# A low-rank adapter product on 64 of its 128 stationary columns, and what reads its result on 64 rows

### What does this kernel compute?

```python
def _L2_cond_ref(x, adapter_mapping, W, b, lora_As, lora_Bs):   # R = 16, SCALING = 2.0
    base_out = jnp.einsum('bti,oi->bto', x, W) + b
    A = lora_As[adapter_mapping]          # (8, 512, 16)
    Bm = lora_Bs[adapter_mapping]         # (8, 16, 512)
    lora_h = jnp.einsum('bti,bir->btr', x, A)
    lora_out = jnp.einsum('btr,bro->bto', lora_h, Bm)
    return base_out + lora_out * SCALING
...
x = x + _L0_ffn_ref(_L0_cond_ref(x, ...), ...)      # attention, then a quantised linear
x = x + _L1_ffn_ref(_L1_cond_ref(x, ...), ...)      # linear by id, then gated experts
x = x + _L2_ffn_ref(_L2_cond_ref(x, ...), ...)      # the adapter above, then router and experts
x = x + _L3_ffn_ref(_L3_cond_ref(x, ...), ...)
```

### What was edited?

`b_la` takes the 64 stationary columns of `la` that hold the adapters of batches 0 to 3 or 4 to 7, and writes rows 0 to 63 of the bank. `b_lora` on ScalarE and VectorE reads those 64 rows, takes the selecting column for the batch's place among its four, and writes rows 0 to 63 or 64 to 127 of `hb`. The products with `lbx` and `lbc` use these 64 rows of both operands. The moving sizes of all products are as before.

```diff
--- before.py
+++ after.py
@@ -422,6 +422,8 @@
         in_chunks = lambda bank: bank.rearrange("p (k n) -> p k n", k=KC)
         halves = lambda bank: bank.bitcast(BF16).rearrange("p (c n) -> p c n", c=2)
         slot = lambda b: b % INFLIGHT
+        HALF_P = P // 2
+        quad = lambda b: slice(b // 4 * HALF_P, (b // 4 + 1) * HALF_P)
 
         block = ctx.enter_context(nc.Block())
 
@@ -828,7 +830,7 @@
 
             def b_lora(b):
                 act.wait_ge(f.h_done, b + 1)
-                act.activation(hb[:, 0, :], up[:, 0:P], ACT.Copy, scale=sel2[:, b:b + 1]).then_inc(f.h_hi, 1)
+                act.activation(hb[quad(b), 0, :], up[0:HALF_P, 0:P], ACT.Copy, scale=sel2[0:HALF_P, b % 4:b % 4 + 1]).then_inc(f.h_hi, 1)
 
             def c_exp(b):
                 act.wait_ge(f.e2_bias, b + 1)
@@ -1326,8 +1328,8 @@
 
             def b_lora(b):
                 dve.wait_ge(f.h_hi, b + 1)
-                dve.scalar_tensor_tensor(out=hb[:, 1, :], in0=up[:, 0:P], scalar=sel2[:, b:b + 1],
-                                         in1=hb[:, 0, :].bitcast(F32), op0=ALU.mult, op1=ALU.subtract).then_inc(f.h_lo, 1)
+                dve.scalar_tensor_tensor(out=hb[quad(b), 1, :], in0=up[0:HALF_P, 0:P], scalar=sel2[0:HALF_P, b % 4:b % 4 + 1],
+                                         in1=hb[quad(b), 0, :].bitcast(F32), op0=ALU.mult, op1=ALU.subtract).then_inc(f.h_lo, 1)
 
             def c_logits(b):
 
@@ -1684,7 +1686,7 @@
                 if b == 0:
                     pe.wait_ge(f.low, part("la"))
                 pe.wait_ge(f.x2_lo, b + 1)
-                product(up[:, 0:P], lambda a, k: la[:, a, k, :], lambda a, k: xb[:, a, k, :], KC).then_inc(f.h_done, 1)
+                product(up[0:HALF_P, 0:P], lambda a, k: la[:, a, k, quad(b)], lambda a, k: xb[:, a, k, :], KC).then_inc(f.h_done, 1)
 
             def b_wx(b):
                 if b == 0:
@@ -1692,14 +1694,14 @@
 
                 pe.wait_ge(f.h_lo, b + 1)
                 product(up_t[:, 0:NX], lambda a, k: xb[:, a, k, :], lambda a, k: wx[:, a, k, :], KC, last=False)
-                product(up_t[:, 0:NX], lambda a, k: hb[:, a, :], lambda a, k: lbx[:, a, :], 1, first=False).then_inc(f.lx_done, 1)
+                product(up_t[:, 0:NX], lambda a, k: hb[quad(b), a, :], lambda a, k: lbx[quad(b), a, :], 1, first=False).then_inc(f.lx_done, 1)
 
             def c_wc(b):
                 if b == 0:
                     pe.wait_ge(f.low, part("ag"))
                 pe.wait_ge(f.res3, b)
                 product(dbank, lambda a, k: xb[:, a, k, :], lambda a, k: wc[:, a, k, :], KC, last=False)
-                product(dbank, lambda a, k: hb[:, a, :], lambda a, k: lbc[:, a, :], 1, first=False, last=False).then_inc(f.wc_done, 1)
+                product(dbank, lambda a, k: hb[quad(b), a, :], lambda a, k: lbc[quad(b), a, :], 1, first=False, last=False).then_inc(f.wc_done, 1)
 
             def c_mix(b):
                 if b == 0:
```

### What did one profiled run look like?

The page is one execution under the profiler, slowest core; times in us unless marked ns, Lnnn a source line. Parts: engine busy times, 40 slices in busy tenths (PEclk is TensorE's granted clock), DMA queues, the critical chain, the costliest instruction groups (busy, mean ns, idle before and its releaser), DMA issues.

```text
span 1502.8 us, 24249 instructions
## 1 busy us (share of the span) xinstructions
PE 1421.4 (95%) x8130; PEld 1202.7 (80%) x8130; DVE 1156.4 (77%) x2776; ACT 953.2 (63%) x2344; POOL 649.6 (43%) x725
## 2 busy tenths in 40 slices
PE   4899999999999999999999999999899898999997
PEld 4688888888888888888888888888777665788875
DVE  7878777888787778778878887788799666777742
ACT  5777777777777777777777777777666433232210
POOL 5544454645464536544654455464432132242210
PEclk9999999999999999999999999999999999999997
DMA  4310210111120102011211021011002252112000
GB/s 145 130 33 29 71 57 29 57 44 63 33 74 30 56 29 71 29 57 34 73 57 36 29 71 57 29 57 31 27 29 99 68 203 75 43 43 71 15 14 15
DMA packets 25500, 83.09 MB, mean 55 GB/s; under 512 B 7184, under 2 KB 8080, under 8 KB 21152
## 3 DMA queue, kind: packets, MB, share of 16 engines
q0 software_dynamic: 13600, 42.48, 8.9%
q1 hardware_dynamic: 11152, 38.90, 7.4%
q10 hardware_dynamic: 624, 0.15, 0.0%
HBM read 79.41 MB, written 2.10 MB: 54 GB/s over the span
## 4 chain that ended last, share of the span: by engine, by line
PE 73%; DVE 17%; issue 4%; ACT 3%; POOL 2%; DMA 0%; DVEq 0%; SPq 0%; POOLq 0%; ACTq 0%
PE M L1559 17%; PE O L1613 14%; PE S L1578 11%; PE M L1813 10%; PE S L1559 7%; PE T L1600 5%; DVE prob L1082 4%; DVE pT L1072 4%; PE T L1901 2%; PE T L1890 1%; PE S L1566 1%; PE T L1559 1%; POOL kv_raw L544 1%; PE T L1619 1%; PE T L1566 1%
## 5 line engine op out<-in xcount | busy, mean ns | idle before, releaser
L544 POOL DMA_INDIRECT kv_raw<-in_kv,rows x256 | 280.5, 1096 | 125.7 <-issue 63.3
L1082 DVE CUSTOM_DVE_ANT_0 prob<-S,mask,rms 128x640 f32<-128x640 f32 x256 | 225.6, 882 | 140.2 <-PE S L1578 138.4
L1578 PE MATMUL S<-kT,qT 128*128 128x320 f32 x1536 | 277.1, 316 | 6.0 <-DVE kT L1411 4.2
L1578 PEld LDWEIGHTS S<-kT,qT 128*128 128x128 f32 x1536 | 236.5, 189 | 42.6 <-issue 30.9
L697 ACT ACTIVATE pT<-T 128x512 fp32r<-128x512 f32 x320 | 188.6, 590 | 123.9 <-PE T L1600 123.3
L611 POOL TENSOR_TENSOR vc<-kv_raw,vc 128x512 fp32r<-128x512 f32 x64 | 82.4, 1287 | 390.6 <-ACT vc L869 390.6
L1613 PE MATMUL O<-pT,vc 128*128 128x512 f32 x768 | 242.1, 423 | 3.5 <-DVE pT L1072 3.0
L1072 DVE TENSOR_TENSOR pT<-T,pT 128x512 fp32r<-128x512 f32 x320 | 220.7, 690 | 28.7 <-ACT pT L697 27.2
L722 ACT ACTIVATE prob<-prob,nbias 128x640 f32<-128x640 f32 x256 | 211.8, 828 | 22.9 <-DVE nbias L1082 15.9
L1813 PE MATMUL M<-wq,xT 128*128 128x512 f32 x768 | 205.0, 414 | 17.8 <-DVE wq L1013 12.7
L1600 PE MATMUL T<-ident,prob 128*128 128x128 f32 x1280 | 192.7, 273 | 2.1 <-DVE prob L1096 2.1
(11 more groups left out here) (291 smaller groups left out, 2361.0 us busy)
## 6 DMA issues: line engine op xcount, KB each, us to landing
wq_raw<-in_wq SPq DMA_DIRECT2D x8, 1024.0 KB, 4.8
wo_raw<-in_wo SPq DMA_DIRECT2D x8, 1024.0 KB, 4.9
wkv_raw<-in_wkv SPq DMA_DIRECT2D x8, 512.0 KB, 3.3
kv_raw<-in_kv,rows POOLq DMA_INDIRECT x256, 3.0
w_raw<-in_w SPq DMA_DIRECT2D x2, 1024.0 KB, 6.4
res<-in_x SPq DMA_DIRECT2D x8, 256.0 KB, 3.1
we_raw<-in_we SPq DMA_DIRECT2D x2, 1024.0 KB, 7.6
out_x<-osb SPq DMA_DIRECT2D x8, 256.0 KB, 2.6
```

Of the source, the lines that this page charges most:

```text
L544: pool.indirect_dma_start(kv_raw[:, n.par, t, :], None, io["kv"], bass.IndirectOffsetOnAxis(ap=rows[:, n.c, t:t + 1], axis=0))\
L1082: dve.tensor_tensor_reduce(prob[:, n.par, h, :].rearrange("p (a k) -> p a k", a=2), S[:, h % 2, :, 0:HALF], mask[:, n.c, :].rearrange("p ( ...
L1578: ins = pe.matmul(S[:, h % 2, half, 0:HALF], qT[:, a, h * P:(h + 1) * P], kT[:, b, half * HALF:(half + 1) * HALF], start=(a == 0 and b == ...
```

### How fast was the old version?

| | us |
|---|---|
| median of 3 runs | 1501.78 |
| lowest, highest | 1501.39, 1502.65 |
| the profiled execution's own time | 1504.56 |
| its span in the trace | 1502.8 |
| mean granted clock of TensorE | 0.983 |
| PE busy | 1421.4 (95%) |
| DVE busy | 1156.4 (77%) |
| ACT busy | 953.2 (63%) |
| POOL busy | 649.6 (43%) |

### What did the forecast say?

The prediction took VectorE to set the middle batches' stretch between x2's second split and the next transpose, with TensorE savings paying only in the last two batches. Their 0.6 us gain gave 1501.2 us, no measurable change, range 1499.8 to 1502.8.

### Did it help?

| | before | after |
|---|---|---|
| median of 7 runs, us | 1502.65 | 1511.60 |
| lowest, highest | 1501.39, 1503.32 | 1507.27, 1514.12 |
| profiled execution's own time | 1504.56 | 1512.50 |
| its span | 1502.8 | 1510.7 |
| granted clock over the span | 0.983 | 0.977 |

A forecast was written before the change was run, and what follows sets the result against it.

The forecast's parts named there:

- The products with `hb` keep their stationary columns and moving sizes: nothing there.: Products with lbx and lbc: a load with 40 rows takes 184 ns, hardly less, so no gain was expected.
- The way to the slower side that the prediction named: Around the product with lbc, every batch: matmuls run out when the array is halved and restored, 3.2 us, 1505.0 us.
- What the product gives up becomes a longer wait, and the end does not move.: First adapter product, middle batches: TensorE already waits 0.29 us for VectorE's hb, so a shorter product gains nothing.
- Only in the last two batches can it pay, 0.3 us each.: First adapter product, last two batches: half of 0.66 us per batch is saved, 0.6 us on the path.

### Why was the prediction wrong?

The forecast was no measurable change, 1501.2 us with a range up to 1502.8; the kernel took 1511.60 us, 0.57% more than 1502.65. The main cause is the 64-row form of the two products with `hb`, the masked result of the first adapter product. These are small products of three matmuls, one with `lbx` behind the product with `wx`, and one with `lbc` behind the product with `wc`. With the first product put back to 128 columns and only the 64-row products left, the kernel took 1510.48 us against 1503.50, 0.43% more (0.26% to 0.60%). The narrow first product alone, with `hb` and its products at full height, cost 0.17% (0.07% to 0.27%), some 0.7 us of its 2.6 us, by an estimate from two waits that are longer there, by clearing the unused half of `hb` twice. Together that is 0.60%, for 0.57% measured. That the sum comes out so near is in part luck: the falls of the clock stand at other places in the three kernels.

**"The products with `hb` keep their stationary columns and moving sizes: nothing there."** This step failed, and it is the largest. A load hardly gets shorter with fewer rows, as the prediction said (184 ns on 64 rows, 190 on 128), but the time isn't in the load. It is in the change between 128 and 64 rows: the first load on either side no longer runs behind the matmul ahead of it and shows 0.35 and 0.37 us of idle time, where there was none. With the 64-row products alone a batch at full clock took 29.38 us on the mean instead of 28.84, and with the three 64-row matmuls with `lbc` spread among those with `wc`, so that TensorE changes three times, 30.17 us. That is 0.40 us for each added change there and back, at an equal number of matmuls. The Trainium skill's page "TensorEngine Tiling (Array Packing)", section "Key Properties", says that changing the tiling mode drains TensorE; this trace agrees, as far as the missing overlap shows it. The change from 128 stationary columns to 64 and back at the first product showed no such pause: in the middle batches neither its loads nor the next ones have idle time ahead of them.

**The way to the slower side that the prediction named**, a run-out of some 0.2 us at each of two changes around `lbc`, 3.2 us in all, was this mechanism with nearly its size (0.45 us a batch measured, 3.6 us in eight). But all ways to a time over 0.2% slower together had only a chance of 7%, with nothing in the trace against this one. And it is less than half of the 8.6 us, as the prediction had no term for the clock.

**"What the product gives up becomes a longer wait, and the end does not move."** The step was that the time saved in the first product, where TensorE waits for VectorE anyway, changes nothing. The first half held: the idle time ahead of the product with `wx` grew, with 0.54 to 0.70 us of it in TensorE's matmuls. The second half failed because a longer wait isn't free for TensorE's clock. In the changed kernel's profile the clock fell to 1.2 GHz a few us behind that wait in four middle batches; the run with only the first product put back to 128 columns waited no longer there than the kernel before and had no such fall, and took 117.5 us for the same four where the changed kernel took 122.4, so 4.9 us is the clock's. Over all traces, one of each kernel, the clock fell in 9 of 15 middle batches where the first product was short (wait of 0.52 us or more), and in 1 of 25 where it was long (0.16 us or less). With `hb` at full height and a narrow first product, the batches that didn't fall took 28.84 to 29.28 us, the longest of them with the clearing in it (28.78 to 29.09 us before), so the wait by itself cost next to nothing. The Trainium skill's page "TensorE: Matmul & The Clock Gate", section "A second HAM failure mode: psum-queue depth-cycling", tells of frequent short idle times between groups of matmuls with which the clock goes up and down; the fall to 0.54 in a 2 us window agrees, though the wait here is for VectorE and the change made only one of them longer in each batch.

**"Only in the last two batches can it pay, 0.3 us each."** The place was right, and the size too small: there the next product followed after 0.72 us instead of 1.33 (1.29 in the last batch but one), so 0.6 us each and 1.2 us in all. That is nearly the whole 0.66 us that the difference of the load times gave, which the prediction had halved without a row for it. It is a small term beside the others.

How it adds up in the profiled executions of the kernel before and the changed one, 7.9 us apart: in the four middle batches 2.2 us of row changes and 4.9 us of clock; 0.4 us in the batch before them, 0.3 us ahead of that, 0.4 us behind the last start of the first product, and 0.2 us back in the last batch but one, where the narrow product pays. So in this execution the clock is the larger part, though the kernel comes within 0.17% of the time before when the 64-row form goes, and stays 0.43% above it when the narrow product goes.

What stays open is which wait brings the clock down in a given execution. With 64 rows at both products and a full-width first product, the clock held in the middle batches and fell one batch later (27.08 us for 23.42). With 64 rows at `lbx` alone the same late fall stood in the profile, behind a wait of 0.55 us for `xd`, a wait that was 0.56 us in the changed kernel and had no fall behind it, and the kernel took 0.15% more (0.04% to 0.26%), although its middle batches were as before. With the first product at full width but cut to seven matmuls, three middle batches fell in the profile, and the median did not move (ratio 0.9995). So that the clock's part follows from small shifts in TensorE's idle time is supported by the count of falls and not proven. Its share of the median is worked out and not isolated: about 2.5 us, the 0.43% less some 4 us of row changes, and most of the 0.17%.

### What carries over to other kernels?

Halving the rows of an operand that stands among full-height products costs TensorE the overlap of the first load at each change: price it by 0.2 us a side (0.40 us for both, as measured here), group such products, or leave them at full height with zeros in the unused rows, as the kernel before does. Where TensorE waits for another engine, time taken off it turns into idle time, and it can cost the clock; with nine useless matmuls in each batch in that place the changed kernel went from 0.57% to 0.31% over the kernel before. A saving on TensorE counts only where TensorE is the engine that ends last.

### What did the runs show of the hardware?

- A change of the contraction rows from 128 to 64 and back cost 0.40 us at full clock, with the first load behind each change standing 0.24 to 0.37 us behind the load ahead of it.
- Twelve matmuls of 128 moving columns with 64 stationary columns started the next group after 0.72 us, and with 128 stationary columns after 1.29 us; at 128 columns it is not the moving side that sets their pace. The change of columns showed no idle time ahead of a load.
- In the batch looked at, the clock fell to its lower level in an engine that was busy for 1.92 us of the 2 us just ahead of the fall, and 1.38 us of the 2 us before those. A fall in a middle batch cost 1.0 to 1.4 us, against the batches of the same execution that didn't fall or, for the changed kernel, against the one with the first product at full width; the fall in the batch behind them cost 3.2 us.
- The same kernel with idle times of 0.54 us or more in each middle batch showed a fall in some of them and none in others; the longest, 0.90 us, had none.
